# Linear-attention softmax of the keys in two groups, with the early group placed beside the last token chunks

### Which function is being tuned?

```python
xn = rmsnorm(x, g_pre)
q, k, v = jnp.split(xn @ w_qkv, 3, axis=-1)      # to heads of 32 features
k = jnp.concatenate([mk, k], axis=-1)            # 4 memory keys
v = jnp.concatenate([mv, v], axis=-1)
q = jax.nn.softmax(q, axis=-2) * SCALE           # over a head's features
k = jax.nn.softmax(k, axis=-1)                   # over all tokens
context = jnp.einsum('bhdn,bhen->bhde', k, v)
out = jnp.einsum('bhde,bhdn->bhen', context, q)
```

### Which lines change?

The keys are split into two groups of blocks. The early group has seven blocks: the text block and the image blocks of the chunks up to the fourteenth; its bias is the maximum of those 14 chunks. The late group has two blocks and the memory keys, with the maximum of all as bias. The early group's sum of products goes to its own PSUM bank, and at the end it and its sum of exps are multiplied with exp(early maximum - whole maximum), called fade, and added to the late ones. The last two chunks are taken out of the loops: the stages of the two are interleaved by hand with the early group's exps, transposes, copies and products, in a fixed order on each engine. For that the statistics and roots have two slots, and three of the nine copies are on ScalarE (COPIES; s is ScalarE, v is VectorE). The functions row_stats, normed_rows, queries_share, turned_rows, keys_queries_values, values, queries_exp, norm_powers and residual_rows hold the bodies that stood in the loops, with the chunk as argument, and those loops end two chunks earlier. The core of the diff:

```diff
+    EARLY = N - 2
+    BLOCKS = [N - 1, *range(N - 1)]
+    FIRST = EARLY * WC // CH
+    COPIES = "ssvsvsvvv"
...
+            norm_powers(C - 2)
+            norm_powers(C - 1)
+            residual_rows(C - 2)
+            split_step(split)
+            residual_rows(C - 1)
+            split += 1
...
-            for i in range(1, C + 2):
-                if i - 2 == C - 1:
...
+            def keys_exp(n):
+                late = int(n >= EARLY)
+                act.activation(kT_all[:, chunk(BLOCKS[n], WC)], kT_all[:, chunk(BLOCKS[n], WC)], ACT.Exp,
+                               bias=kneg[:, late:late + 1], accum_out=zparts[:, n:n + 1]).then_inc(ek_ready, 1)
+            def keys_copied(n):
+                act.wait_ge(e_psum, n + 1)
+                act.activation(ekT[n % 2].rearrange("p t d -> p (t d)"), p_eT[n % 2][:], ACT.Copy).then_inc(eT_act, 1)
...
+            act.wait_ge(kneg_early, 2)
+            keys_exp(0)
+            keys_exp(1)
+            keys_exp(2)
+            keys(C - 3)
+            values(C - 3)
+            keys_copied(0)
+            queries_kept(C - 4)
+            keys_exp(3)
+            rows_high(C - 2)
+            queries_exp(C - 3)
+            keys_copied(1)
+            keys_exp(4)
+            keys_exp(5)
+            keys(C - 2)
+            rows_high(C - 1)
+            values(C - 2)
+            queries_kept(C - 3)
+            queries_exp(C - 2)
+            keys_copied(3)
+            keys_exp(6)
+            keys(C - 1)
+            values(C - 1)
+            queries_kept(C - 2)
+            keys_copied(5)
+            act.wait_ge(kstep, C + 3)
+            keys_exp(7)
+            keys_exp(8)
+            act.activation(mem_e[:], mk[:], ACT.Exp, bias=kneg[:, 1:2], accum_out=zparts[:, N:N + 1]).then_inc(mem_exp, 1)
+            act.activation(fade[:], kmax[:, 0:1], ACT.Exp, bias=kneg[:, 1:2]).then_inc(fade_ready, 1)
+            queries_exp(C - 1)
...
+            def turned_keys(n):
+                pe.wait_ge(ek_ready, n + 1)
+                if n < 2:
+                    pe.wait_ge(h_taken, CI - 1 + n)
+                for t in range(WIDE):
+                    mm = pe.transpose(p_eT[n % 2][:, chunk(t, P)], kT_all[:, BLOCKS[n] * WC + t * P:BLOCKS[n] * WC + (t + 1) * P],
+                                      ident[:])
+                mm.then_inc(e_psum, 1)
+            def context(n):
+                pe.wait_ge(*copied(n))
+                late = n >= EARLY
+                if n == EARLY:
+                    pe.wait_ge(k_kept, C)
+                pe.wait_ge(v_kept, C if late else FIRST)
+                for t in range(WIDE):
+                    mm = pe.matmul((p_k if late else p_c)[:, 0:P], ekT[n % 2][:, t, :], v_all[:, BLOCKS[n] * WIDE + t, :],
+                                   start=(n in (0, EARLY) and t == 0), stop=(n in (EARLY - 1, N - 1) and t == WIDE - 1))
+                return mm
...
+            turned_keys(0)
+            turned_keys(1)
+            turned_rows(C - 2)
+            context(0)
+            turned_keys(2)
+            keys_queries_values(C - 2)
+            turned_rows(C - 1)
+            turned_queries(C - 3)
+            context(1)
+            turned_keys(3)
+            context(2)
+            turned_keys(4)
+            keys_queries_values(C - 1)
+            turned_queries(C - 2)
+            context(3)
+            turned_keys(5)
+            context(4)
+            turned_keys(6)
+            context(5)
+            context(6).then_inc(early_psum, 1)
             pe.wait_ge(uT_ready, C)
             pe.wait_ge(mem_exp, 1)
             pe.transpose(p_mem[0:MEM, 0:P], mem_e[:], ident[:]).then_inc(mem_tr, 1)
-            pe.wait_ge(v_kept, C)
-            for j in range(N + 1):
-                if j < N:
-                    pe.wait_ge(ek_ready, j + 1)
-                    reach(pe, eT_ready, j - 1)
-                    for t in range(WIDE):
-                        mm = pe.transpose(p_eT[j % 2][:, chunk(t, P)], kT_all[:, j * WC + t * P:j * WC + (t + 1) * P],
-                                          ident[:])
-                    mm.then_inc(e_psum, 1)
-                if j == 0:
-                    pe.wait_ge(mem_trs, 1)
-                    pe.matmul(p_c[:, 0:P], mem_eT[:], mv[:], start=True, stop=False)
-                else:
-                    pe.wait_ge(eT_ready, j)
-                    for t in range(WIDE):
-                        mm = pe.matmul(p_c[:, 0:P], ekT[(j - 1) % 2][:, t, :], v_all[:, (j - 1) * WIDE + t, :],
-                                       start=False, stop=(j == N and t == WIDE - 1))
-            mm.then_inc(c_psum, 1)
+            turned_keys(7)
+            turned_keys(8)
+            context(7)
+            pe.wait_ge(mem_trs, 1)
+            pe.matmul(p_k[:, 0:P], mem_eT[:], mv[:], start=False, stop=False)
+            context(8).then_inc(c_psum, 1)
             turned_queries(C - 1)
...
+                if d == FIRST:
+                    dve.tensor_reduce(kmax[:, 0:1], kmx[:, 0:FIRST], AX.X, ALU.max).then_inc(kneg_early, 1)
+                    dve.wait_ge(kneg_early, 1)
+                    dve.tensor_scalar(kneg[:, 0:1], kmax[:, 0:1], -1.0, None, ALU.mult).then_inc(kneg_early, 1)
...
+            row_stats(C - 2)
+            take(CI - 1)
+            row_stats(C - 1)
+            normed_rows(C - 2)
+            queries(C - 3, q3, qt3(C - 3))
+            keys_max(C - 3)
+            rows_low(C - 2)
+            normed_rows(C - 1)
+            queries_share(C - 3)
+            keys_copied(2)
+            queries(C - 2, q3, qt3(C - 2))
+            rows_low(C - 1)
+            keys_copied(4)
+            keys_max(C - 2)
+            queries_share(C - 2)
+            keys_max(C - 1)
+            dve.wait_ge(kstep, C + 1)
+            dve.tensor_reduce(kmax[:, 1:2], kmx[:], AX.X, ALU.max).then_inc(kstep, 1)
+            dve.wait_ge(kstep, C + 2)
+            dve.tensor_scalar(kneg[:, 1:2], kmax[:, 1:2], -1.0, None, ALU.mult).then_inc(kstep, 1)
+            queries(C - 1, q3, qt3(C - 1))
+            keys_copied(6)
             dve.wait_ge(mem_tr, 1)
             dve.tensor_copy(mem_eT[:], p_mem[0:MEM, 0:P]).then_inc(mem_trs, 1)
-            for j in range(N):
-                dve.wait_ge(e_psum, j + 1)
-                dve.tensor_copy(ekT[j % 2].rearrange("p t d -> p (t d)"), p_eT[j % 2][:]).then_inc(eT_ready, 1)
-            dve.tensor_reduce(zsum[:], zparts[:], AX.X, ALU.add).then_inc(zstep, 1)
-            dve.wait_ge(zstep, 1)
-            dve.reciprocal(zinv[:], zsum[:]).then_inc(zstep, 1)
+            keys_copied(7)
+            keys_copied(8)
+            queries_share(C - 1)
+            dve.wait_ge(ek_ready, N)
+            dve.wait_ge(mem_exp, 1)
+            dve.tensor_reduce(zsum[:, 0:1], zparts[:, 0:EARLY], AX.X, ALU.add).then_inc(zstep, 1)
+            dve.tensor_reduce(zsum[:, 1:2], zparts[:, EARLY:N + 1], AX.X, ALU.add).then_inc(zstep, 1)
             dve.wait_ge(zstep, 2)
+            dve.wait_ge(fade_ready, 1)
+            dve.scalar_tensor_tensor(ztot[:], zsum[:, 0:1], fade[:, 0:1], zsum[:, 1:2], ALU.mult, ALU.add)\
+                .then_inc(zstep, 1)
+            dve.wait_ge(zstep, 3)
+            dve.reciprocal(zinv[:], ztot[:]).then_inc(zstep, 1)
+            dve.wait_ge(zstep, 4)
+            dve.wait_ge(early_psum, 1)
+            dve.tensor_scalar(csum[:], p_c[:, 0:P], fade[:, 0:1], None, ALU.mult).then_inc(csum_ready, 1)
             dve.wait_ge(c_psum, 1)
-            dve.scalar_tensor_tensor(cnorm[:], p_c[:, 0:P], zinv[:, 0:1], head_mask[:], ALU.mult, ALU.mult)\
+            dve.wait_ge(csum_ready, 1)
+            dve.tensor_tensor(csum[:], csum[:], p_k[:, 0:P], ALU.add).then_inc(csum_ready, 1)
+            dve.wait_ge(csum_ready, 2)
+            dve.scalar_tensor_tensor(cnorm[:], csum[:], zinv[:, 0:1], head_mask[:], ALU.mult, ALU.mult)\
                 .then_inc(cn_ready, 1)
```

More of the change, by code:

```diff
@@ L73, in token_phase @@
     assert N * WC == T
+    EARLY = N - 2
+    BLOCKS = [N - 1, *range(N - 1)]
+    FIRST = EARLY * WC // CH
+    COPIES = "ssvsvsvvv"
+    assert CT * CH == WC and len(COPIES) == N
     with ExitStack() as ctx:
@@ L104, in token_phase @@
         kmx = sb("kmx", [P, C + 1])
-        kmax = sb("kmax", [P, 1])
-        kneg = sb("kneg", [P, 1])
+        kmax = sb("kmax", [P, 2])
+        kneg = sb("kneg", [P, 2])
         zparts = sb("zparts", [P, N + 1])
-        zsum = sb("zsum", [P, 1])
+        zsum = sb("zsum", [P, 2])
+        ztot = sb("ztot", [P, 1])
+        fade = sb("fade", [P, 1])
+        csum = sb("csum", [P, P])
         zinv = sb("zinv", [P, 1])
@@ L125, in token_phase @@
         mvar = sb("mvar", [P, WIDE, 2])
-        vroot = sb("vroot", [P, 2, TPC])
-        proot = sb("proot", [P, 2, TPC])
+        vroot = [sb(f"vroot{i}", [P, 2, TPC]) for i in range(2)]
+        proot = [sb(f"proot{i}", [P, 2, TPC]) for i in range(2)]
         nrm = sb("nrm", [P, TPC])
@@ L222, in token_phase @@
         e_psum = sem("e_psum")
-        eT_ready = sem("eT_ready")
```

(170 more changed lines are left out.)

26 lines of the change are left out of this document (removed).

### Where does the old version spend its time?

How to read it: one execution, slowest core, us unless ns; L and a number is a source line. 1 busy time by engine, 2 the same in 40 slices (tenths; PEclk the granted TensorE clock), 3 DMA queues, 4 the chain that set the end, 5 groups by cost and what they waited for, 6 DMA issues and landing times.

```text
span 670.4 us, 22894 instructions; the slowest of 8 cores (665.8 to 670.4 us)
## 1 busy us (share of the span) xinstructions
PE 611.1 (91%) x9404; PEld 563.6 (84%) x9404; DVE 478.8 (71%) x1583; ACT 376.7 (56%) x1208; POOL 272.5 (41%) x440
## 2 busy tenths in 40 slices
PE   2997999998698966999999999999999999999793
PEld 1786888887486755999999999999999999999633
DVE  5668887887545993676767676777767677777794
ACT  4676887884234984454545454545454454545484
POOL 3577777776743532222222222222222222222284
PEclk9989999999689995999999999999999999999987
DMA  6510111100000000000000000000000000000005
GB/s 174 188 33 17 33 33 32 34 17 1 1 1 0 2 0 1 3 2 3 3 3 3 3 3 3 2 4 3 2 3 3 3 2 3 3 2 3 2 0 143
DMA packets 12395, 13.05 MB, mean 19 GB/s; under 512 B 1656, under 2 KB 11262, under 8 KB 12032
## 3 DMA queue, kind: packets, MB, share of 16 engines
q1 hardware_dynamic: 12288, 11.56, 6.1%
HBM read 9.20 MB, written 2.36 MB: 17 GB/s over the span
## 4 chain that ended last, share of the span: by engine, by line
PE 56%; DVE 2%; issue 1%; POOL 1%; ACT 0%; DVEq 0%; POOLq 0%; ACTq 0%
PE g L1151 27%; PE g L1182 27%; PE g L1210 1%; PE g L1216 1%; DVE w L1330 1%; DVE inc L1339 0%; POOL sums L1055 0%; POOL sums L1061 0%; DVE cpair L1276 0%; ACT incs L1115 0%; DVE inc L1335 0%; DVE cpair L1271 0%; POOL hid L966 0%; ACT sums L1120 0%; ACT gi L1079 0%
## 5 line engine op out<-in xcount | busy, mean ns | idle before, releaser
L1182 PE MATMUL g<-hop,whh 128*128 128x72 f16 x5712 | 205.3, 198 | 2.2 <-DVE hop L1281 2.2
L1151 PE MATMUL g<-xr_words,wih 128*128 128x216 f16 x1920 | 202.6, 259 | 3.2 <-PEq L75 3.2
L1182 PEld LDWEIGHTS g<-hop,whh 128*128 128x128 f16 x5712 | 200.5, 100 | 2.9 <-DVE hop L1281 2.6
L1151 PEld LDWEIGHTS g<-xr_words,wih 128*128 128x128 f16 x1920 | 175.7, 98 | 4.7 <-issue 3.6
L1079 ACT ACTIVATE gi<-g 128x144 f32<-128x144 f32 x240 | 56.7, 288 | 153.2 <-PE g L1182 148.9
L1271 DVE SCALAR_TENSOR_TENSOR cpair<-gi 128x72 f32<-128x72 f32 x240 | 49.9, 235 | 94.6 <-ACT gi L1079 94.6
L966 POOL TENSOR_TENSOR hid<-fo,tc 128x72 f32<-128x72 f32 x128 | 48.4, 399 | 148.8 <-ACT tc L1087 148.8
L1276 DVE TENSOR_TENSOR_SCAN cpair<-fo,cpair 128x144 f32<-128x144 f32 x240 | 97.4, 447 | 0.5 <-ACT fo L1082 0.5
L966 POOL TENSOR_TENSOR warm_h<-fo,tc 128x72 f32<-128x72 f32 x112 | 41.4, 387 | 128.7 <-ACT tc L1087 128.7
L1087 ACT ACTIVATE tc<-cpair 128x72 f32<-128x72 f32 x240 | 64.4, 268 | 30.9 <-DVE cpair L1276 20.9
L1082 ACT ACTIVATE fo<-g 128x144 f32<-128x144 f32 x240 | 73.6, 307 | 6.3 <-PE g L1151 0.6
(11 more groups left out here) (161 smaller groups left out, 761.9 us busy)
## 6 DMA issues: line engine op xcount, KB each, us to landing
xc<-x SPq DMA_DIRECT2D x16, 256.0 KB, 2.9
out<-inc SPq DMA_DIRECT2D x9, 256.0 KB, 2.8
xr_words<-w_ih SPq DMA_DIRECT2D x1, 1024.0 KB
xr_words<-w_hh SPq DMA_DIRECT2D x1, 1024.0 KB, 6.6
wun_both<-w_spline SPq DMA_DIRECT2D x3, 256.0 KB, 5.4
rows<-txt SPq DMA_DIRECT2D x2, 256.0 KB, 7.2
ekT_both<-w_ih SPq DMA_DIRECT2D x1, 512.0 KB
squares<-w_qkv SPq DMA_DIRECT2D x1, 384.0 KB, 6.7
```

What stands on the lines that cost most here:

```text
L1151: return pe.matmul(gates(s, half, pair)[:, g, :, :], wih[:, wp, kc, m, :], xr[:, xp, kc, l0:l0 + GROUP, k0:k0 + S], start=(g == 0 and kc = ...
L1182: last = pe.matmul(gates(s, half, m // 2)[:, m % 2, k, :], whh[:, part[0], kc, half * 4 + m, :], hop[:, par, part[1], kc, :], start=False, ...
```

### How fast was the old version?

| What | us |
|---|---|
| Time, median of 3 runs | 674.12 (673.94 to 683.19) |
| The profiled execution's own time | 672.57 |
| Its span (the slowest core, from the first to the last instruction) | 670.4 |
| Spans of the 8 cores | 665.8 to 670.4 |
| PE (TensorE matmuls) busy | 611.1 (91% of the span) |
| DVE (VectorE) busy | 478.8 (71%) |
| ACT (ScalarE) busy | 376.7 (56%) |
| POOL (GpSimd) busy | 272.5 (41%) |
| L644, transposes of exp'd keys, 36 instructions | 6.0 on PE |
| L653, products of keys and values, 72 instructions | 10.8 on PE |
| L840, copies of turned keys, 9 instructions | 6.2 on DVE |

### Did it help?

The edit saved 1.4% of the run time.

The changed kernel takes 0.9857 of the time before (95% interval 0.9818 to 0.9896), 1.43%, or about 9.6 us of some 673 us, less. In some executions of either kernel the cores of one die are slower; the ratio leaves these out (with them the medians of four runs are 670.4 us after and 674.03 us before), and where too few others were left, in three of the experiments, there is no ratio and only the stages are read. The profiled execution took 663.97 us, its slowest core (core 3) 661.9 us.

What follows compares the result with a forecast made beforehand. The prediction took no engine to be full between the last token chunks and the attention output, where work runs as a chain of waits. Its terms, -10.0 - 3.5 + 3.3 + 1.5 = -8.7 us, gave 665.5 us, range 660 to 671 us.

Steps and rivals of the forecast that it cites:

- Ten microseconds leave the tail, seven blocks of 1.43 us: Tail from the whole maximum to the normalization, 18.35 us: seven of nine blocks need only the early maximum, 10.0 us less.
- The two key matmuls come 3.5 us closer: Last two chunks: the last rows are taken earlier, so the 9.07 us between their key matmuls shrink by 3.5 us.
- About 3.3 us of early blocks don't fit into the holes: Last chunks: PE idles about 6.7 us against 10.0 us of early blocks, so about 3.3 us are given back.
- The strongest way to a slower kernel: In-order queues: early blocks delay the last chunk by their whole 10.0 us, no overlap gained; it ends near 676 us.
- Rescaling costs 1.5 us: VectorE, joining the two groups: added sums, a product and an addition cost 1.5 us by estimate.
- What follows merely starts earlier: Everything behind the changed stretch only starts earlier; the sum gives it no term of its own.

### Why was the prediction right, and which of its terms were not?

The forecast was 8.7 us less, to 665.5 us; measured are 9.6 us less by the ratio, and 9.40 us in the stretch from the second last token rows to the LSTM's first matmul (98.76 us before, 89.36 after, means of eight cores).

The main cause of the gain is that the chain of waits in this stretch became shorter: with TensorE's clock held at its full level by added matmuls in the kernel before as in the changed one, the stretch takes 94.66 and 86.91 us, 7.75 us apart, of the 9.40 us in all. Of these, interleaving the last two chunks is worth 4.29 us (interleaving alone, clock held: 90.37 us) and the early group, added to that, 3.46 us. The clock comes on top, twice: the kernel before loses 4.10 us to it in the chunks and the tail (98.76 against 94.66 us), which the changed kernel keeps, and the changed kernel loses 2.45 us to it afterwards (89.36 against 86.91 us). The sum is -4.29 - 3.46 - 4.10 + 2.45 = -9.40 us. The split goes in this order of adding; since each part alone gave 6.4 us at the clock it got, the parts share idle time, and another order would give other shares. Two things stand inside them. In the kernel before with the added matmuls the clock still fell on one core; the other seven take 94.46 us. And with interleaving alone the last queries' multiply on VectorE waited 0.48 us for a GpSimd subtraction, on every core. Without these 0.48 us, by estimate, interleaving is worth 4.6 to 4.8 us, and the early group 3.0 us as it stands, or 4.7 us once its own wait for GpSimd is taken out too (85.22 us with one multiply moved).

Point by point:

- *Ten microseconds leave the tail, seven blocks of 1.43 us.* The mechanism is right, the size is not: from the maximum to the normalization 17.39 us became 10.75, 6.64 us less, and only 5.69 of them against interleaving alone at the full clock (16.44 us). The 1.43 us per block held some blocks at the low clock; at the full one the copies follow each other by 1.33 us (192.68 to 194.01 us in the kernel before). Two things hold the tail up. The early blocks aren't done when the maximum is there: their last products end 4.5 us behind it (180.87 against 176.35 us) and the late transposes stand behind them in TensorE's queue. And the last queries' multiply on VectorE took 2.35 us instead of 0.42, as long as GpSimd's subtraction of two operands ran, with the normalization behind it. Moving that one multiply ahead of the late copies gave this stage 9.07 us.
- *The two key matmuls come 3.5 us closer.* They came 9.07 - 5.40 = 3.67 us closer, but that this is so near the estimate is luck: with the clock held they stood 7.10 us apart in the kernel before and 4.03 us with interleaving alone, so that the clock gave 1.97 us and the interleaving 3.07 us, and the early blocks between them took 1.37 us back. The stage around them gained more, 21.60 to 16.39 us, because its matmuls also ran at the full clock: with the clock held alone, the kernel before needed 18.73 us.
- *About 3.3 us of early blocks don't fit into the holes.* They lengthen the stage to the maximum by 16.39 - 14.16 = 2.23 us against interleaving alone at the full clock; a further part is the early work behind the maximum. The strongest way to a slower kernel, the whole 10 us ahead of the last chunk, didn't come about.
- *Rescaling costs 1.5 us.* In the changed kernel it did: from the first of the two sums at 185.62 us to the normalization at 187.10 us are 1.48 us, all behind the last product's end at 184.87 us. But it stood there only because the multiply ahead of it in VectorE's queue waited for GpSimd, 2.35 - 0.42 = 1.93 us, which the forecast did not have. With the multiply moved, most of the rescaling is done before the last product is ready, and only the addition is left on the path, 182.85 - 182.53 = 0.32 us.
- *What follows merely starts earlier.* This step failed: the stage from the normalization to the LSTM went from 59.77 to 62.22 us. TensorE waited for the normalization, its clock fell to 0.50 (1.2 GHz), and the output's first matmuls ran at that level. With 22 added matmuls in those waits the stage took 59.76 us again.

The forecast saw the low clock in the profile of before, but gave it no term. The two terms that it lacked, -4.10 and +2.45 us, are -1.65 us together; with the clock held in both kernels the change gave 7.75 us where the forecast had 8.7. The tail gave 5.40 of them (16.16 to 10.76 us) where the forecast had 10.0 less 1.5, and the stage ahead of it 2.34 us (18.73 to 16.39) where it had 3.5 less 3.3. That the sum came out near the measured one is luck, by errors that offset each other; the sign, and a gain of this order, come from the mechanism that it named.

The Trainium skill, "SBUF — State Buffer", section "Who interferes with whom", says that a VectorE instruction with two SBUF inputs contends with a GpSimd instruction that reads SBUF, by a lock held for the whole instruction. The trace agrees for GpSimd's subtraction (2.35 us). Beside GpSimd's multiplication by a constant, which reads SBUF too, the same multiply took 0.42 us when it began in the middle of it, and 0.86 us when both began within 0.03 us (with the early group alone); there the measurement decides.

### What carries over to other kernels?

When work is moved from a tail into the waits ahead of it, count what it does to TensorE's granted clock at both ends: the filled stretch may run faster than its rows of before, and the emptied one slower. To tell a shorter chain from a faster clock, fill TensorE's waits with matmuls that do nothing, in both kernels, and compare stage by stage on every core. Look at what stands in each queue directly ahead of the operation that ends the stage: one multiply for a later consumer, placed two copies too late, cost 4.14 us here.

### What did the runs show of the hardware?

- Matmuls without any use made the kernel before faster, 0.9909 of its time (0.9877 to 0.9941): TensorE's clock stayed at 1.00, where on core 5 it lay between 0.54 and 0.82 from 168 to 184 us, after TensorE had waited 2.65 us for VectorE's normalized rows and 1.57 us for their turned copy. The same 24 matmuls of a chunk take 1.50 us at 1.00 and, on core 5 of the kernel before, 2.77 us from 180.36 us on, where the clock was 0.54.
- Where a clock change falls differs between cores of one execution: from the maximum to the normalization the cores of the kernel before took 16.70 to 18.35 us, and with the clock held seven of eight took 15.95 to 15.97 us.
- VectorE's multiply of two SBUF tensors waited for GpSimd's two-operand subtraction until that had ended: it took 2.35 us when it began 0.06 us behind the subtraction's start (the changed kernel), 2.00 us when it began 0.41 us behind (the early group without interleaving) and 0.90 us when it began 1.52 us behind (interleaving with the clock held), and each time it ended 0.3 us after the subtraction, on every core. The other way round, a subtraction that began 0.09 us behind such a multiply took 2.32 us instead of 2.12, and the multiply its 0.43. The multiply took 0.42 us in the middle of GpSimd's one-operand operations in the run that moved it. The multiply's wait in the changed kernel also set off the clock's fall behind it: without it the clock stayed at 1.00, and 1.68 us in one stage became 4.14 us in two.
